# A pairwise-interaction tower: 192 instead of 128 of the 496 field pairs with the batch on partitions, a sixth of them summed by VectorE

### What does this kernel compute?

```python
e = jnp.stack([tbl_f[ids[:, f]] for f in range(32)], axis=1)      # 2048 x 32 x 64
p, q = e[:, ids_x, :], e[:, ids_y, :]                             # 496 pairs i < j
pw = jnp.einsum('bpi,pij->bpj', p, w)
z = jnp.einsum('bpj,bpj->bp', pw, q)
h = jnp.concatenate([z, dense_ctx], axis=1)
h = jnp.maximum(h @ W_top1 + b_top1, 0.0)                         # 512 wide
h = jnp.maximum(h @ W_top2 + b_top2, 0.0)                         # 256 wide
y = h @ W_top3
```

### What was edited?

The list CROSS grows from 8 to 12 entries, so a tile has 76 column units (38 quads) and 48 cross units. The cross units with number n, n % 6 == 2, are summed by one VectorE reduction in place of 16 ScalarE activations. The transposes of `vT` go two twins at a time (one at a time in the first tile) into a slot of the `proj` ring, and VectorE copies them out. The sums of the first four CROSS entries are added into the third `z_ps` bank by four matmuls of a tile, the event G. The quads' reductions are placed at the end of visits of six column units instead of four, and the copy of a finished bank (Z) stands behind the quad that fills it; `prod` has ten slots instead of eight. The second hidden layer is kept in `z_sb`. The lone units' operands are laid out anew.

```diff
-CROSS = {2: [15, 14], 1: [13, 12, 11], 0: [7, 6, 5]}
+CROSS = {2: [15, 14, 13, 12], 1: [13, 12, 11, 10], 0: [7, 6, 5, 4]}
...
-VISIT = 4
+VISIT = 6
+SHARED = 4
...
+def by_vector(n):
+    return n % 6 == 2
...
-GROUP_RING, PROJ_RING, PROD_RING, CROSS_RING = 3, 3, 8, 2
+GROUP_RING, PROJ_RING, PROD_RING, CROSS_RING = 3, 3, 10, 2
 SUM_LAG = 3
-LEAD = 6
+LEAD = 5
+TOWER_VISITS = [0, 1, 2, 3, 4, 6, 8, 10]
...
+            if (t, u) in turns:
+                out.append(turns[t, u])
+            while quads and quads[0][2] + PROJ_RING <= place(t, u):
+                add_quad(out, *quads.pop(0)[:2])
...
+def add_quad(out, t, q):
+    out.append(("R", t, q))
+    if q == QUADS - 4:
+        out.append(("G", t, 0))
+    if q % SLOTS == SLOTS - 1 or q == QUADS - 1:
+        out.append(("Z", t, q // SLOTS))
...
-            def turned(t, k):
-                m = TWINS - 1 - k
-                act.wait_ge(s_turn, t * TWINS + k + 1)
-                if t:
-                    act.wait_ge(s_prod, last_use(t - 1, m) + 1)
-                act.activation(vT[:, m, 0:width(t)], desk_ps[:, 0:width(t)], ACT.Copy).then_inc(s_vt, 1)
...
+            def turned(t, ks):
+                dve.wait_ge(s_turn, turn_count(t, ks[0]))
+                slot = proj[RING.index(("T", t, ks)) % PROJ_RING]
+                m = TWINS - 1 - ks[-1]
+                dve.tensor_copy(vT[:, m:m + len(ks), 0:width(t)], slot[:, 0:len(ks), 0:width(t)]).then_inc(s_vt, 1)
...
-                wait(dve, s_sum, n - CROSS_RING + 1)
+                if n >= CROSS_RING:
+                    dve.wait_ge(*summed(n - CROSS_RING))
...
+            def sum_cross(t, u):
+                _, s, g, blk = UNITS[t][u]
+                n = nth(t, u)
+                dve.wait_ge(s_prod, UNIT0[t] + u + 1)
+                wait(dve, s_flip, t)
+                at = cross_at(s, g)
+                dve.tensor_reduce(z_x[:, blk, at:at + PER_CROSS],
+                                  prod_x[:, n % CROSS_RING, :].rearrange("p (n c) -> p n c", c=EMBED),
+                                  AX.X, ALU.add).then_inc(s_sum[1], 1)
...
+            def add_shared(t):
+                all_summed(t, [("cross", *x) for x in CROSSES[:SHARED]])
+                if t == 0:
+                    pe.wait_ge(s_zero, 1)
+                for blk in range(TILE_BLOCKS[t]):
+                    pe.matmul(z_ps[:, blk * P:(blk + 1) * P], lhsT=z_x[:, blk, 0:P], rhs=ident[:, :],
+                              start=False, stop=False)
```

More of the change, by code:

```diff
@@ L146, in chunk_pairs @@
         return [(2 * a + n, 2 * m), (2 * a + n, 2 * m + 1)]
-    b = 4 * a + 2 * n
-    return [(2 * b + 2, 2 * b + 3), (2 * b, 2 * b + 1)]
+    return [(2 * b, 2 * b + 1) for b in (GROUP * a + 2 * n, GROUP * a + 2 * n + 1)]
 def z_row(c, half):
@@ L153, in z_row, with cross_at @@
     return bank * P + 32 * group + 2 * quad + half
+def cross_at(s, g):
+    n = CROSSES.index((s, g))
+    return 32 * n + 12 if n < SHARED else P + (n - SHARED) * PER_CROSS
 def cross_row(s, g, n, field):
-    return CROSS_BANK * P + CROSSES.index((s, g)) * PER_CROSS + n * 2 * GROUP + field
+    return (CROSS_BANK - 1) * P + cross_at(s, g) + n * 2 * GROUP + field
 def dense_row(d):
     return (CROSS_BANK - 1) * P + 32 * (d // 4) + 28 + d % 4
-GROUP_RING, PROJ_RING, PROD_RING, CROSS_RING = 3, 3, 8, 2
+def by_vector(n):
+    return n % 6 == 2
@@ L165, with column @@
+GROUP_RING, PROJ_RING, PROD_RING, CROSS_RING = 3, 3, 10, 2
 SUM_LAG = 3
-LEAD = 6
+LEAD = 5
+TOWER_VISITS = [0, 1, 2, 3, 4, 6, 8, 10]
 def schedule():
-    after = {}
-    mid = [(t, unit_of_column(t, n)) for t in range(TILES) for n in range(1, COLUMNS, VISIT)]
-    end = [(t, unit_of_column(t, n)) for t in range(TILES) for n in range(3, COLUMNS, VISIT)]
     def place(t, u):
         return UNIT0[t] + u
+    def column(n):
+        return n // COLUMNS, unit_of_column(n // COLUMNS, n % COLUMNS)
+    ends = [column(n) for n in range(VISIT - 1, TILES * COLUMNS, VISIT)]
+    mids = [column(n) for n in range(VISIT // 2 - 1, TILES * COLUMNS, VISIT)]
+    turns = {}
@@ L181, in schedule @@
     for t in range(1, TILES):
-        limit = None
-        for k in range(TWINS - 1, -1, -1):
-            m = TWINS - 1 - k
+        limit = ends[-1]
+        for k in range(TWINS - 2, -1, -2):
             first = min(u for u, x in enumerate(UNITS[t]) if turned_for(x) > k)
[L186 to L190, removed]
-            limit = spot
@@ L192, in schedule @@
[L192 to L200, removed]
+            spot = max(s for s in ends if place(*s) <= place(t, first) - LEAD and s < limit and s not in turns)
+            for m in (TWINS - 1 - k, TWINS - 2 - k):
+                assert place(*spot) >= last_use(t - 1, m), (t, k, spot, last_use(t - 1, m), UNIT0[t])
@@ L201, in schedule @@
+            turns[spot] = ("T", t, (k, k + 1))
+            limit = spot
+    towers = {}
+    for t in range(1, TILES):
+        spots = [s for s in mids if s[0] == t and s[1] > 1]
+        for n, v in enumerate(TOWER_VISITS):
+            towers[spots[v]] = ("M", t - 1, n - 1) if n else ("F", t - 1, 0)
+    out, cross, quads, turned = [], [], [], 0
     for t in range(TILES):
@@ L203, in schedule @@
             if t == 0:
-                for k in range(turned, turned_for(x)):
-                    out.append(("T", 0, k))
+                out += [("T", 0, (k,)) for k in range(turned, turned_for(x))]
                 turned = max(turned, turned_for(x))
-            lone = {h for h in range(GROUPS) if ("T", t, TWINS - 1 - GROUP * h) in out and ("L", t, h) not in out
-                    and place(t, u) >= lone_before(t, h) + SUM_LAG or x[:2] == ("lone", h)}
-            out += [("L", t, h) for h in sorted(lone) if ("L", t, h) not in out]
+            for h in range(GROUPS):
+                done = {k for e in out if e[:2] == ("T", t) for k in e[2]}
+                ready = TWINS - 1 - GROUP * h in done and place(t, u) >= lone_before(t, h) + SUM_LAG
+                if ("L", t, h) not in out and (ready or x[:2] == ("lone", h)):
+                    out.append(("L", t, h))
@@ L210, in schedule @@
             out.append(("U", t, u))
-            while waiting and place(*waiting[0]) + SUM_LAG <= place(t, u):
-                out.append(("S", *waiting.pop(0)))
+            for c in list(cross):
+                if place(*c) + (1 if by_vector(nth(*c)) else SUM_LAG) <= place(t, u):
+                    out.append(("S", *c))
+                    cross.remove(c)
             if x[0] == "cross":
-                waiting.append((t, u))
+                cross.append((t, u))
                 continue
-            if (t, u) in after:
-                out.append(after[t, u])
@@ L218, in schedule @@
-            if (t, u) in items:
-                out.append(items[t, u])
-            n = nth(t, u) - t * COLUMNS
+            n = nth(t, u)
+            if n % 2:
+                quads.append((t, n % COLUMNS // 2, place(t, u)))
+            if (t, u) in towers:
+                out.append(towers[t, u])
             if n % VISIT < VISIT - 1:
                 continue
[L223 to L237, removed]
+            if (t, u) in turns:
+                out.append(turns[t, u])
+            while quads and quads[0][2] + PROJ_RING <= place(t, u):
+                add_quad(out, *quads.pop(0)[:2])
@@ L240, with turn_count @@
+    out += [("S", *w) for w in cross]
+    for q in quads:
+        add_quad(out, *q[:2])
+    return out + [("F", TILES - 1, 0)] + [("M", TILES - 1, n) for n in range(MLP)]
+def add_quad(out, t, q):
[4 more added lines that the diff above has]
+        out.append(("Z", t, q // SLOTS))
 EVENTS = schedule()
+TURNS = [e for e in EVENTS if e[0] == "T"]
+RING = [e for e in EVENTS if e[0] in "TU"]
+def turn_count(t, k):
+    return [n for n, e in enumerate(TURNS) if e[1] == t and k in e[2]][0] + 1
@@ L264, in tower_kernel @@
         prod_x = sb("prod_x", [P, CROSS_RING, 2 * GROUP_COLS])
-        z_x = sb("z_x", [P, BLOCKS, P])
+        z_x = sb("z_x", [P, BLOCKS, 2 * P])
         sel = sb("sel", [P, 2 * 32])
@@ L294, in tower_kernel @@
         s_red = sem("reduced")
-        s_sum = sem("cross_summed")
+        s_sum = [sem("cross_summed_by_scalar"), sem("cross_summed_by_vector")]
+        s_zero = sem("z_x_cleared")
         s_flip = sem("cross_sums_turned")
@@ L320, in group_slot, with summed @@
             return (t * GROUPS + GROUPS - 1 - g) % GROUP_RING
+        def summed(n):
+            mine = by_vector(n)
+            return s_sum[mine], sum(by_vector(x) == mine for x in range(n + 1))
         def group_turn(t, k):
@@ L346, in _ @@
                         old_t, old_g = (turn - GROUP_RING) // GROUPS, GROUPS - 1 - (turn - GROUP_RING) % GROUPS
-                        pool.wait_ge(s_turn, (turn - GROUP_RING) * GROUP + k % GROUP + 1)
+                        pool.wait_ge(s_turn, turn_count(old_t, (GROUPS - 1 - old_g) * GROUP + k % GROUP))
                         if k % GROUP == 0 and old_g in CROSS:
@@ L370, in dense_rows @@
```

(109 more changed lines are left out.)

6 lines of the change are left out of this document (1 added, 5 removed).

### What does the profiler show before the change?

How to read it: one execution, slowest core, us unless ns; L and a number is a source line. 1 busy time by engine, 2 the same in 40 slices (tenths; PEclk the granted TensorE clock), 3 DMA queues, 4 the chain that set the end, 5 groups by cost and what they waited for, 6 DMA issues and landing times.

```text
span 862.5 us, 14816 instructions
## 1 busy us (share of the span) xinstructions
PE 796.5 (92%) x4048; PEld 286.6 (33%) x4048; DVE 575.2 (67%) x499; ACT 602.2 (70%) x4281; POOL 484.1 (56%) x518
## 2 busy tenths in 40 slices
PE   0367999899999999999999999999999999999988
PEld 0123333333333333333333333333333333333333
DVE  0133778688885556888875556788885556888850
ACT  0011688899968568888778568897787557898762
POOL 6777777777777777637257777637347770000000
PEclk9998999999999999999999999999999999999999
DMA  8311311111111111101001111101001110000000
GB/s 312 126 26 28 100 27 28 27 27 28 29 26 27 27 30 27 24 14 28 12 18 28 27 29 27 26 11 27 15 15 28 28 29 6 1 1 2 1 0 1
DMA packets 18498, 27.86 MB, mean 32 GB/s; under 512 B 8865, under 2 KB 9137, under 8 KB 17777
## 3 DMA queue, kind: packets, MB, share of 16 engines
q0 software_dynamic: 16384, 16.81, 8.5%
q1 hardware_dynamic: 1312, 8.53, 2.6%
q10 hardware_dynamic: 720, 1.58, 0.5%
HBM read 26.87 MB, written 0.01 MB: 31 GB/s over the span
## 4 chain that ended last, share of the span: by engine, by line
PE 82%; POOL 7%; ACT 6%; issue 3%; DVE 1%; DMA 1%; DVEq 0%; ACTq 0%
PE proj L557 34%; PE z_ps L571 18%; PE proj L560 13%; POOL rows L354 7%; PE desk_ps L591 6%; ACT prod_x L431 5%; PE proj L547 3%; PE desk_ps L531 3%; PE desk_ps L598 3%; PE proj L591 1%; DVE prod L500 1%; DVE prod_x L513 0%; PE proj L598 0%; ACT vT L410 0%; DMA rows<-tbl,ids_sb 0%
## 5 line engine op out<-in xcount | busy, mean ns | idle before, releaser
L354 POOL DMA_INDIRECT rows<-tbl,ids_sb x512 | 483.4, 944 | 229.0 <-issue 153.9
L500 DVE TENSOR_TENSOR prod<-proj,vT 128x1024 f32<-128x1024 f32 x352 | 416.0, 1217 | 174.3 <-PE proj L557 173.8
L431 ACT ACTIVATE prod_x<-prod_x 128x64 f32<-128x64 f32 x2048 | 489.6, 242 | 46.4 <-DVE prod_x L513 32.8
L431 ACT ACTIVATION_READ_ACCUMULATOR prod_x<-prod_x 128x1 f32 x2048 | 385.9, 188 | 0.0
L557 PE MATMUL proj<-vT,w_sb 64*128 64x512 f32 x1408 | 364.4, 625 | 12.9 <-issue 5.8
L513 DVE TENSOR_TENSOR prod_x<-proj,rows 128x1024 f32<-128x1024 f32 x128 | 156.1, 1219 | 73.1 <-PE proj L560 68.4
L557 PEld LDWEIGHTS proj<-vT,w_sb 64*128 64x128 f32 x1408 | 129.1, 190 | 203.0 <-issue 117.0
L571 PE MATMUL z_ps<-prod,sel 128*32 128x512 f32 x1472 | 176.7, 598 | 0.0
L560 PE MATMUL proj<-w_sb,vT 64*128 64x512 f32 x512 | 138.3, 616 | 0.0
L410 ACT ACTIVATE vT<-desk_ps 128x512 f32<-128x512 f32 x64 | 37.7, 589 | 119.7 <-PE desk_ps L531 119.7
L531 PE MATMUL desk_ps<-ident,rows 128*128 128x128 f32 x256 | 44.0, 297 | 44.7 <-DMA rows<-tbl,ids_sb 42.2
(11 more groups left out here) (28 smaller groups left out, 95.3 us busy)
## 6 DMA issues: line engine op xcount, KB each, us to landing
rows<-tbl,ids_sb POOLq DMA_INDIRECT x512, 2.4
w_sb<-w_cols SPq DMA_DIRECT2D x1, 2944.0 KB, 23.7
w_sb<-w_cols SPq DMA_DIRECT2D x1, 1920.0 KB, 16.0
w_sb<-w_cols SPq DMA_DIRECT2D x1, 1408.0 KB, 11.2
w_sb<-w_cols SPq DMA_DIRECT2D x1, 1024.0 KB, 7.5
w_sb<-w ACTq DMA_DIRECT2D x1, 1024.0 KB
w_sb<-w ACTq DMA_DIRECT2D x1, 512.0 KB
w_sb<-w_cols SPq DMA_DIRECT2D x1, 384.0 KB, 3.1
```

Of the source, the lines that this page charges most:

```text
L354: pool.indirect_dma_start(rows[:, turn % GROUP_RING, blk, at:at + EMBED], None, tables[field], bass.IndirectOffsetOnAxis(ap=ids_sb[:, FIRS ...
L431: last = act.activation(x, x, ACT.Copy, accum_out=z_x[:, blk, at + p:at + p + 1])
L500: dve.tensor_tensor(prod[:, n % PROD_RING, :, 0:width(t)], proj[U % PROJ_RING][:, :, 0:width(t)], target, ALU.mult).then_inc(s_prod, 1)
```

### What were the times without the change?

| | |
|---|---|
| median of 3 runs | 866.72 us (865.59 to 866.72) |
| the profiled execution | 864.43 us, its span 862.5 us |
| TensorE (PE) busy | 796.5 us, 92% |
| VectorE (DVE) busy | 575.2 us, 67% |
| ScalarE (ACT) busy | 602.2 us, 70% |
| GpSimd (POOL) busy | 484.1 us, 56% |
| chain that ended last | PE 82%, POOL 7%, ACT 6%, issue 3% |

### Did it help?

The edit cost 8.9% of the run time.

The kernel after the change takes 943.3 us (943.0 to 943.6) against 866.2 us before: 1.0895 times, with a 95% interval of 1.0876 to 1.0914. It is 77 us slower, where 856 us was predicted. The profiled execution took 943.6 us, its span is 941.7 us.

The account below looks back on a forecast made before the run. TensorE was taken to bound the kernel, 796.5 us busy. From 866.7 us, minus 28 for its lost work, plus 12 in the first tile and 5 for bank copies and rings, gave 856 us, range 838 to 878 at 8 in 10.

Parts of the forecast that it names:

- The gain: On TensorE: 64 of 368 column units lose their 0.48 us sum, 31 us; added matmuls cost 3 us; net about 28 us.
- The step that failed: In a later tile TensorE needs about 190 us, ScalarE and VectorE about 170, so TensorE still leads, narrowly.
- The allowance of 5 us: Bank copies between two reductions make TensorE wait for ScalarE's queue; this and the tighter rings cost 5 us.
- The way to a slower kernel: Each of 12 bank copies holds TensorE 3.8 us, rings stall more: about 878 us; chance of slower 0.37.
- The 12 us in the first tile: Fewer column units run while rows arrive, and 40 cross sums (153 us) fill ScalarE from about 70 us: 12 us lost.

### Why was the prediction wrong?

The kernel got slower by 77 us where 10 us less had been forecast. The main cause is the hand-over of cross products between VectorE, which writes them, and ScalarE, which sums them, through two `prod_x` buffers: with more cross units, and a sixth of them summed by VectorE, each of the two engines now waits for the other, and TensorE, which had bounded the kernel, waits behind them. With a third buffer and the same sums the kernel took 908.5 us in place of 943.3, so 35 us are this hand-over and not the sums' total. With half of each of ScalarE's sums left out, and two buffers, it took 888.4 us: 55 us hang on the sums in one way or the other. The second cause is the copy of a full `z_ps` bank, which ScalarE makes and TensorE waits for: with the reductions behind it put off, and nothing else, the kernel took 927.7 us, 16 us less. With both mended it took 886.2 us, 57 us less.

- **The gain: TensorE loses 31 us of reductions, 28 us net, all of it on the path.** The removed work was right: the reductions went from 176.7 to 148.0 us. But TensorE was no longer full. It stood idle for 148 us of the span instead of 66 (941.7 - 793.7, and 862.5 - 796.5). With three buffers, and reductions no longer directly behind a bank copy, the later tiles took 190.5 to 193.7 us, 3 to 6 us less than before: there a part of the gain is real, though less than the 7 us a tile that were forecast.
- **The step that failed: in a later tile TensorE needs about 190 us, ScalarE and VectorE about 170, so TensorE leads.** The busy times were right (in the changed kernel ScalarE has 169 to 172 us and VectorE 158 to 161 in a later tile), and the conclusion was wrong. It compares sums over a whole tile and takes the engines as independent. They are tied in the order product, sum, next product, with two buffers: VectorE's products waited 59.2 us for ScalarE (before 3.7), ScalarE 83.8 us for VectorE's products (before 32.8). With three buffers the first of these waits fell to 7.8 us, the second to 62.7. The later tiles grew by 8, 13 and 8 us instead of shrinking by 7.
- **The allowance of 5 us for the bank copies and the tighter rings.** Far too small: the bank copies cost 16 us and the two-buffer ring 35 us, 57 us together. A bank's copy takes 0.57 us, but TensorE waited up to 3.9 us for it, since a cross sum of 3.8 us was ahead of it in ScalarE's queue. The way to a slower kernel that the prediction named had the same two parts, twelve bank copies that each hold TensorE for 3.8 us and some stalls of the rings, but the sizes the wrong way round. Its total of 878 us also doesn't follow from its terms: twelve times 3.8 us in place of the 5 allowed would make about 897 us.
- **The 12 us in the first tile, where ScalarE was to be full from about 70 us until 235 to 240 us.** The first tile grew by 51 us. The start was put too early: 70 us fits eight twins' 64 gathers at the 0.94 us that each takes, but they follow one another every 1.25 us (0.94 us and 0.30 us between), so eight twins have landed at about 84 us, and the first cross product ran at 94 us. Until then only 12 units ran where the kernel before had done 19: TensorE was busy for 16.1 us between 40 and 80 us, before for 25.8. From there on a part of the loss is again the hand-over: from 200 to 240 us TensorE was busy for 32.5 of 40 us, for 36.8 with a third buffer, and for 39.97 once ScalarE's sums were halved.
- **The clock, which the prediction left out.** Between 60 and 80 us TensorE was granted 0.50 of full speed, the lower of its two levels, after it had stood idle between arriving twins; before it was 0.74 there. The Trainium skill, "TensorE: Matmul & The Clock Gate", section "What's actually happening", says that the throttled state is the default and that activity releases it; from 40 us on the traces agree, with 0.50 in the emptier stretch and 1.00 where TensorE was full. The profile shows 1.00 for the first 40 us too, where TensorE was busy for less than 9 us, and that does not fit. A wait can so cost twice. After the wait of 3.9 us for a bank copy the granted clock was 0.74 from 174.4 to 181 us, and the eight matmuls of a lone unit (four pairs of fields that share a twin) took 1.98 us there, against 1.09 at full clock. Over the first tile the granted clock was 0.97 before, 0.89 after and 0.90 with both causes mended; what this costs was not separated.
- **What the prediction didn't look at: the rest of the change.** With 128 pairs put back on partitions and everything else kept, the kernel took 888.8 us, 24 us more than before. Of this, part is again the reductions behind bank copies, on which TensorE waited 10.8 us in that run; taking the first tile's transposes back to ScalarE besides gave 881.1 us, with a first tile of 220 instead of 228 us, though the ranges of the two times overlap.

Shown by runs are the 55 us of the sums, the 35 us of the third buffer, the 16 us of the bank copies, and the 24 us of the rework at 128 pairs. These overlap and are not to be added, except for the third buffer and the bank copies, which were run together. What stays open is the first tile: with both mended it still took 243 us against 212. By the trace of that kernel the loss has two parts. At 100 us it had ended 16 products where the kernel before had ended 24, and at 210 us 78 against 99; later the distance hardly grows. The first eight are the late start. Of the rest, the waits of TensorE for VectorE's copies of transposed twins are some 9 us more than they were for ScalarE's. No run took either away in that kernel, so how much of the 31 us is whose is not shown.

### What carries over to other kernels?

When two engines take turns on the same buffers, a sum of busy times per stage isn't enough: follow one buffer from its writer to its reader and back, and ask what the reader has in reserve at the moment when it is done. Giving part of one queue's work to a second engine can open a gap in the first one's queue; here one buffer more took 35 us off. A short copy on which the critical engine waits costs what stands ahead of it in its queue (0.57 us of copy, up to 3.9 us of wait), so keep other work of the critical engine between the last write of a bank and the next one.

### What did the runs show of the hardware?

VectorE's reduction over 1024 elements into 16 took 1.209 us, no more than a product of 1024 elements (1.216 to 1.220 us). The Trainium skill, "VectorE: DVE Perf Modes", section "Rules for kernel authors", calls `tensor_reduce` the slowest operation of VectorE; for this fp32 shape the trace doesn't show it slower than the products, which also read a `proj` slot.

The new layout of the lone units, in which TensorE projects the pairs of two fields of one twin, made their projections faster, which had not been expected. Before, their eight matmuls ran in four pairs, from 174.38 to 176.24 us in one unit of the kernel before, 1.86 us. At full clock the eight now take 1.02 to 1.13 us; 1.02 us is this piece of the chain of the kernel after (start, us, what). The four 64x64 products of a unit seem to run side by side now; which part of the new layout does it was not tested:

```profile
515.47 1.02 PE proj L608 x8
```

The same eight behind a wait, at the lower clock, and at full clock, in TensorE's timeline of the kernel after:

```profile
177.27 1.98 PE L608 MATMUL proj<-vT,w_lone_sb 64*64 64x512 f32 x8
...
515.39 1.09 PE L608 MATMUL proj<-vT,w_lone_sb 64*64 64x512 f32 x8
```

Over 16 units this is some 13 us less of TensorE's time, which the prediction's sum had not counted.
